# Cross attention: the exponential of six heads taken head by head on ScalarE, ten heads as before

## What was changed

The parts stay six and ten heads, and each now has banks of its own: SCORES becomes 0 to 462, 462 to 848 and 846 to 1232, so that bank 1 holds the six heads and banks 2 and 3 five heads each (386 columns with one column more than needed, which keeps the number even). For the six heads VectorE only takes the negated maximum (first_max). ScalarE then reads each head straight from bank 1, 77 columns, adds that as the bias, takes the exponential into pc, and has the engine's accumulator give the sum (sum1), six instructions in place of one. VectorE's subtraction and sum for six heads are gone; the reciprocal stays, and GpSimd's product too. The ten heads keep maximum, subtraction, exponential, sum, reciprocal and product, through views of two banks of five heads. Since ScalarE now reads bank 1, the scores wait for the exponential of the six heads of the tile before (pexp_ready) beside VectorE's subtraction of its ten heads (sc_read).

```diff
...
-    SCORES = [(c0, min(c0 + 512, HK)) for c0 in range(0, HK, 512)]
+    HEADS_A = 6
+    HEADS_B = (H1 - HEADS_A) // 2
+    SCORES = [(0, HEADS_A * C), (HEADS_A * C, (HEADS_A + HEADS_B) * C + 1), ((HEADS_A + HEADS_B) * C - 1, HK)]
     TB = S // P
     PAIRS = TB // 2
-    HEADS_A = 512 // C
     PARTS = [(0, HEADS_A), (HEADS_A, H1)]
...
             if exists(n - 1):
-                pe.wait_ge(sc_read, 2 * n)
+                pe.wait_ge(sc_read, n)
+                pe.wait_ge(pexp_ready, 2 * n - 1)
             for i, (c0, c1) in enumerate(SCORES):
...
     def dve_cross(dve):
-        def subtract_max(n, p, part):
-            h0, h1 = PARTS[part]
-            sc = PSf[:, 512 + h0 * C:512 + h1 * C].rearrange("p (h c) -> p h c", c=C)
-            pr = pc[:, p, h0 * C:h1 * C].rearrange("p (h c) -> p h c", c=C)
-            dve.wait_ge(sc_done, 2 * n + part + 1)
-            dve.tensor_reduce(mx1[:, p, h0:h1], sc, AX.X, ALU.max).then_inc(c_max, 1)
-            dve.wait_ge(c_max, 2 * n + part + 1)
-            dve.tensor_tensor(pr, sc, by_head(mx1, p, h0, h1), ALU.subtract).then_inc(sc_read, 1)
+        def first_max(n, p):
+            sc = PSf[:, 512:512 + HEADS_A * C].rearrange("p (h c) -> p h c", c=C)
+            dve.wait_ge(sc_done, 2 * n + 1)
+            dve.tensor_reduce(mx1[:, p, 0:HEADS_A], sc, AX.X, ALU.max, negate=True).then_inc(c_max, 1)
+
+        def subtract_max(n, p):
+            sc = PSf[:, 1024:1024 + 2 * 513].rearrange("p (a x) -> p a x", a=2)[:, :, 0:HEADS_B * C]
+            sc = sc.rearrange("p a (h c) -> p a h c", c=C)
+            pr = pc[:, p, HEADS_A * C:HK].rearrange("p (a h c) -> p a h c", a=2, c=C)
+            most = mx1[:, p, HEADS_A:H1].rearrange("p (a h) -> p a h", a=2)
+            dve.wait_ge(sc_done, 2 * n + 2)
+            dve.tensor_reduce(most, sc, AX.X, ALU.max).then_inc(c_max, 1)
+            dve.wait_ge(c_max, 2 * n + 2)
+            dve.tensor_tensor(pr, sc, most.unsqueeze(3).to_broadcast([P, 2, HEADS_B, C]), ALU.subtract).then_inc(sc_read, 1)
...
             dve.wait_ge(pexp_ready, 2 * n + part + 1)
-            dve.tensor_reduce(sum1[:, p, h0:h1], pr, AX.X, ALU.add).then_inc(c_sum, 1)
-            dve.wait_ge(c_sum, 4 * n + 2 * part + 1)
+            if part == 1:
+                dve.tensor_reduce(sum1[:, p, h0:h1], pr, AX.X, ALU.add).then_inc(c_sum, 1)
+                dve.wait_ge(c_sum, 3 * n + 2)
             dve.reciprocal(sum1[:, p, h0:h1], sum1[:, p, h0:h1]).then_inc(c_sum, 1)
             if part == 1:
-                dve.wait_ge(c_sum, 4 * n + 2 * part + 2)
+                dve.wait_ge(c_sum, 3 * n + 3)
                 dve.tensor_tensor(pr, pr, by_head(sum1, p, h0, h1), ALU.mult).then_inc(pnorm_ready, 1)
...
             if exists(n + 1):
-                subtract_max(n + 1, 1 - p, 0)
-                subtract_max(n + 1, 1 - p, 1)
+                first_max(n + 1, 1 - p)
+                subtract_max(n + 1, 1 - p)
                 divide_by_sum(n + 1, 1 - p, 0)
...
-        for part in range(2):
-            subtract_max(0, 0, part)
+        first_max(0, 0)
+        subtract_max(0, 0)
         cross_z_low(dve, 1, 1)
...
         def numerators(n, p, part):
-            h0, h1 = PARTS[part]
-            act.wait_ge(sc_read, 2 * n + part + 1)
-            pr = pc[:, p, h0 * C:h1 * C]
-            act.activation(pr, pr, ACT.Exp).then_inc(pexp_ready, 1)
+            if part == 0:
+                act.wait_ge(c_max, 2 * n + 1)
+                for h in range(HEADS_A):
+                    last = act.activation(pc[:, p, h * C:h * C + C], PS[:, 1, h * C:h * C + C], ACT.Exp,
+                                          bias=mx1[:, p, h:h + 1], accum_out=sum1[:, p, h:h + 1])
+                last.then_inc(pexp_ready, 1)
+            else:
+                act.wait_ge(sc_read, n + 1)
+                pr = pc[:, p, HEADS_A * C:HK]
+                act.activation(pr, pr, ACT.Exp).then_inc(pexp_ready, 1)
...
             pr = pc[:, p, h0 * C:h1 * C].rearrange("p (h c) -> p h c", c=C)
-            pool.wait_ge(c_sum, 4 * n + 2)
+            pool.wait_ge(c_sum, 3 * n + 1)
             pool.tensor_tensor(pr, pr, by_head(sum1, p, h0, h1), ALU.mult).then_inc(pnorm_ready, 1)
...
         pe.wait_ge(x3T_ready, NT)
-        pe.wait_ge(sc_read, 2 * NT)
+        pe.wait_ge(sc_read, NT)
         pe.wait_ge(const_set, 7)
...
```

## The program it belongs to

```python
q = (query @ Wq + bq).reshape(b, sq, N_HEAD, KEY_DIM)
k = (key @ Wk + bk).reshape(b, key.shape[1], N_HEAD, KEY_DIM)
v = (value @ Wv + bv).reshape(b, value.shape[1], N_HEAD, VALUE_DIM)
scores = jnp.einsum('bqhd,bkhd->bhqk', q, k) / TEMP
attn = jax.nn.softmax(scores, axis=-1)
out = jnp.einsum('bhqk,bkhd->bqhd', attn, v).reshape(b, sq, N_HEAD * VALUE_DIM)
out = out @ Wo + bo + residual
```

## Where the time went without the edit

| | |
|---|---|
| three runs, us | 933.48, 933.51, 934.38 (median 933.51) |
| profiled execution, us | 934.85 |
| its span, us | 932.9 |
| mean granted clock of TensorE | 0.956 |
| TensorE matmuls busy, us | 857.2 (92%), 4926 instructions |
| VectorE busy, us | 606.0 (65%), 1279 instructions |
| ScalarE busy, us | 406.7 (44%), 831 instructions |
| GpSimd busy, us | 240.8 (26%), 367 instructions |

### One profiled run, no edit

How to read it: one execution, slowest core, us unless ns; L and a number is a source line. 1 busy time by engine, 2 the same in 40 slices (tenths; PEclk the granted TensorE clock), 3 DMA queues, 4 the chain that set the end, 5 groups by cost and what they waited for, 6 DMA issues and landing times.

```text
span 932.9 us, 15219 instructions
## 1 busy us (share of the span) xinstructions
PE 857.2 (92%) x4926; PEld 711.3 (76%) x4927; DVE 606.0 (65%) x1279; ACT 406.7 (44%) x831; POOL 240.8 (26%) x367
## 2 busy tenths in 40 slices
PE   8968999989599998899999679999998789999996
PEld 6757888756488886646888568888887789999995
DVE  4856888748478887755776468899985713333332
ACT  2835666637467675457555123333332012232221
POOL 3653000055100000200010114555543522332231
PEclk9968999999799999999999879999999789999999
DMA  7200000000000000212000081000000454455510
GB/s 264 78 1 1 1 1 1 1 1 0 1 1 1 1 1 1 91 55 73 1 0 0 1 310 63 12 13 12 18 11 12 143 185 154 170 169 185 190 64 9
DMA packets 30250, 53.50 MB, mean 57 GB/s; under 512 B 3538, under 2 KB 21878, under 8 KB 30070
## 3 DMA queue, kind: packets, MB, share of 16 engines
q1 hardware_dynamic: 27331, 48.44, 15.3%
q0 software_dynamic: 2272, 4.21, 1.2%
q10 hardware_dynamic: 594, 0.19, 0.1%
HBM read 47.02 MB, written 5.11 MB: 56 GB/s over the span
## 4 chain that ended last, share of the span: by engine, by line
PE 70%; DVE 17%; issue 6%; ACT 5%; POOL 1%; DMA 1%; DVEq 0%; ACTq 0%; POOLq 0%
PE PS L1932 9%; PE PS L725 9%; PE PS L1943 9%; PE PS L769 7%; PE PS L1322 4%; PE PS L1190 4%; PE PS L600 3%; PE PS L782 3%; PE PS L783 3%; PE PS L1342 2%; PE PS L757 2%; DVE sum L1430 2%; PE PS L609 2%; PE PS L1333 2%; PE PS L988 2%
## 5 line engine op out<-in xcount | busy, mean ns | idle before, releaser
L856 DVE TENSOR_TENSOR PL<-PS,PH 128x512 fp32r<-128x512 f32 x144 | 98.0, 687 | 39.6 <-ACT PH L931 39.0
L931 ACT ACTIVATE PH<-PS 128x512 fp32r<-128x512 f32 x144 | 84.5, 595 | 58.6 <-PE PS L769 57.5
L769 PE MATMUL PS<-ident,prob 128*128 128x128 f32 (+1 forms) x576 | 93.0, 286 | 4.2 <-DVE PL L856 4.0
L922 ACT ACTIVATE prob<-PS,nmax 128x1101 f32<-128x1101 f32 x64 | 75.5, 1180 | 45.0 <-DVE nmax L841 29.7
L769 PEld LDWEIGHTS PS<-ident,prob 128*128 128x128 f32 (+1 forms) x576 | 67.0, 145 | 28.9 <-DVE PL L856 21.5
L1932 PEld LDWEIGHTS PS<-xeT,w 128*128 128x128 f32 x736 | 85.6, 192 | 3.5 <-issue 1.3
L725 PE MATMUL PS<-KH,QS 128*128 128x78 f32 (+1 forms) x182 | 75.2, 413 | 13.8 <-ACT prob L922 12.9
L1932 PE MATMUL PS<-xeT,w 128*128 128x128 f32 x736 | 86.1, 275 | 1.9 <-ACT xeT L1892 1.9
L1943 PE MATMUL PS<-w,hT 128*128 x368 | 83.2, 379 | 0.0
L1900 ACT ACTIVATE hT<-PS,vec 128x128 f32<-128x128 f32 x92 | 26.3, 368 | 116.5 <-PE PS L1932 116.4
L1943 PEld LDWEIGHTS PS<-w,hT 128*128 128x128 f32 x368 | 68.2, 190 | 8.5
(11 more groups left out here) (280 smaller groups left out, 1933.0 us busy)
## 6 DMA issues: line engine op xcount, KB each, us to landing
w<-in_L_ffn_W SPq DMA_DIRECT2D x31, 1024.0 KB, 4.9
XR<-in_x SPq DMA_DIRECT2D x4, 512.0 KB, 5.3
routed<-XR SPq DMA_DIRECT2D x16, 128.0 KB, 1.7
vw<-vwn SPq DMA_DIRECT2D x14, 77.0 KB
wk<-in_L_xattn_Wk SPq DMA_DIRECT2D x1, 1024.0 KB, 8.6
wv<-in_L_xattn_Wv SPq DMA_DIRECT2D x1, 1024.0 KB, 10.5
wq<-in_L_xattn_Wq SPq DMA_DIRECT2D x1, 1024.0 KB, 12.4
wo<-in_L_xattn_Wo SPq DMA_DIRECT2D x1, 1024.0 KB, 13.9
```

The lines of the kernel that those rows point to most:

```text
L769: last = pe.transpose(PS[0:key_rows(j), bank_of(m, j), s * P:s * P + P], prob[:, m % 2, s, j * P:j * P + key_rows(j)], ident[:])
L856: dve.tensor_tensor(PL[0:r, at, :], PS[0:r, bank_of(m, j), :], PH[0:r, at, :].bitcast(F32), ALU.subtract) \
L922: act.activation(prob[:, m % 2, s, :], PSf[:, at:at + KEYS], ACT.Exp, bias=nmax[:, m % 2, s:s + 1], accum_out=lsum[:, m % 3, s:s + 1]).the ...
L931: act.activation(PH[0:r, at, :], PS[0:r, bank_of(m, j), :], ACT.Copy).then_inc(tile_high, 1)
```

## Measured

The kernel needs nearly the same time, 0.19% less.

The change ran in 932.61 us (median of 14 runs, 931.41 to 935.16), the kernel before on the same chip in 934.38 us (median of 14): ratio 0.9981, 95% interval 0.9972 to 0.9990. That is 1.77 us or 0.19% less (0.9 to 2.6 us by the interval), where the forecast was 1.98 us less, and just inside the 0.2% that the prediction took as the edge of what can be told from no change. The profiled execution took 933.11 us with a span of 931.1, against 934.85 and 932.9.

A forecast was written before the change was run, and what follows sets the result against it. TensorE, busy 112.93 of 115 us in the steady cross attention, was taken as the bound, tied to the other engines by two loops. Terms -0.74 - 0.2 - 1.44 + 0.4 = -1.98 us gave a 931.5 us median, range 930.2 to 934.2.

The forecast's parts named there:

- The five late tiles: Cross attention tiles where VectorE's softmax delays TensorE: without the subtraction, 0.11 us back in three, about 0.2 in two, together 0.74.
- the first loop: TensorE turns next z, ScalarE copies zcH, VectorE makes zcL, next scores start: 10.84 us a turn, said to end last.
- The sum over ten heads: VectorE's ten-head sum starts 0.1 us earlier, no longer behind the six-head sum; counts in tiles 1 and 2, 0.2 us together.
- The score widths: TensorE's scores at 462, 386, 386 columns cost 3.92 us a tile against 4.01: 0.09 less, 1.44 us over 16 tiles.
- By columns alone: Rival: matmul time goes by columns, so the new score widths gain nothing; 933.0 us, chance 0.13.
- Tile 0: ScalarE's six heads stand behind zcH of tile 1, so the ten heads' exponential comes 0.5 us later: 0.4 us lost.
- The rest is nothing: The scores' new wait is met over 4 us earlier, views read as many elements, last tile's softmax counts nothing: 0 us.
- ScalarE's six heads: Six exponentials of 77 columns with sum reads, 0.33 to 0.35 us a head: 2.0 us a tile, bounds 1.3 and 3.1.
- ScalarE as the bound: Rival: six heads on ScalarE take longer than their room in the tiles; 3.8 us slower, 937.3 us, chance 0.13.
- More comes back: Rival: VectorE's free time removes all 2.07 us of TensorE idle in the steady part, 1.3 more; 930.2 us, chance 0.1.
- The clock comes back later: Rival: tile 0's later restart keeps TensorE at half speed 2.5 us longer, costing 1.25 us; 932.8 us, chance 0.06.

The follow-up runs named there:

- e4: The change with one wait fewer on TensorE ahead of a tile's scores (the wait for the scores read dropped): 932.18 us, ratio 0.9975 to the kernel before.
- e5: The change with the turns of x3 and z ahead of the last two value products and zcL ahead of the residual: 930.08 us, ratio 0.9943.
- e1: The kernel before with only the new score widths (462, 386, 386), VectorE keeping its subtraction and sum of six heads: 934.41 us, ratio 1.0001.
- e8: The change with the first three heads of each tile done twice on ScalarE, with a wait between: 937.06 us, ratio 1.0020 to the kernel before.
- e3: The change with tile 0's six heads ahead of zcH of tile 1 in ScalarE's order: 933.06 us, ratio 0.9984 to the kernel before.
- e7: The change with the edits of e5, e4 and e3 together: 930.40 us, ratio 0.9951 to the kernel before.
- e2: The change with banks 2 and 3 filled to 400 columns, so scores last about as long as before: 934.08 us, ratio 1.0001 to the kernel before.
- e9: The change with the wait for zcL put last of the three waits ahead of a tile's scores: 932.63 us, ratio 0.9979 to the kernel before.

## Review

### Why the prediction came out as it did

The direction and the sum held: 1.98 us less forecast, 1.77 measured, and 2.11 in the stage that it was worked out for. That the sum comes so near is in part luck. For tiles 3 to 14 it had 0.74 + 12 x 0.09 = 1.82 us, and the trace gives 1.5, chiefly for a loss at the loop's top that it put at nothing. For tiles 0 to 2 it had 0.07 (0.2 and 0.27 gained, 0.4 lost), and the trace gives 0.6, by the estimate above mostly the clock's. The median itself, 932.61 for a forecast of 931.5, is higher chiefly because the kernel before also ran higher on this chip (934.38 against 933.51). By the prediction's own terms:

- **The five late tiles** (0.74 forecast): 0.61 by the time from turn to scores. Tiles 5, 7 and 8 gave 0.54 of 0.51 forecast. Tiles 11 and 13 gave 0.03 and 0.04 in place of 0.11 each, since zcL ends 0.08 later after the turn there than in tiles 9, 10 and 12 (1.68 against 1.60); e4 and e5 keep this, so it is neither the second wait nor the softmax. The raw records of ScalarE's queue show where it comes from (start us, us, instruction, line):

```
tile 10, turn 653.44
653.856 0.385 ACTIVATE L1530 zcH, waits for the turn
tile 11, turn 664.23
664.641 0.035 ALU_OP   L1529 waits for the turn
664.721 0.384 ACTIVATE L1530 zcH
```

In tiles 11 and 13 a register instruction carries the wait for the turn and zcH starts 0.08 behind it, as on TensorE in e4. The kernel before has the same there (666.932 and 667.012). So the step that failed is the 1.74 of tile 10, which the sum took as what is left in tile 11: the first loop of tiles 11 and 13 was 0.08 longer already, and only 0.03 to 0.04 of their 0.11 was lateness.

- **The sum over ten heads** (0.2 in tiles 1 and 2): the sum starts 0.03 us after its exponential's end in place of 0.13 to 0.14, and from the maximum over ten heads to the next scores tiles 1 and 2 each take about 0.1 less.
- **The score widths** (0.09 a tile): 386 columns took 0.174 to 0.176 and 462 took 0.203 to 0.213, by tile, where 0.176 and 0.209 were forecast from rows of 256 and 512. In tiles 3 to 14 the work up to the turn is 0.10 shorter on average, 0.03 to 0.06 in tiles 3 to 7 and 0.11 to 0.16 after them: in tiles 3 to 7 the 386 columns took 0.176 and the 512 of before 0.230, later 0.174 and 0.232; why stays open. By columns alone, the rival, it would not have moved. The gap that the Trainium skill, "TensorE: Matmul & The Clock Gate", section Back-to-back issue gap, gives for an isolated matmul of 386 columns is 386/2.4 + 2.5 ns, 0.163 us (an estimate); the measured 0.174 lies above it, as the rows of before did for other widths. This term was sized well but stood on an unspoken condition: added as if it were free of the others, it is only worth its size where the late tiles are gone, as e1 shows.
- **Tile 0** (0.4 lost): 0.29 lost. The six heads took 1.80 us to the start of the next exponential and not the 2.0 taken, and the ten heads' exponential was 0.32 late and not 0.5.
- **"The rest is nothing"** failed in one place. The prediction found that the new wait of the scores is met 4 us earlier and costed it at nothing; the wait itself costs 0.09 us in the three tiles at the loop's top, 0.27 in all, as e4 shows, since a register instruction then stands behind the wait for zcL.
- **ScalarE's six heads** (2.0 us in a tile): 1.95. ScalarE's busy time rose by 21.9 us and not by some 40; the page of the profile counts overlapping records once, and 16 x 1.95 less the 9.4 of the exponential of 462 columns taken out is 21.8 of it. The error was to count an exponential and the read of its sum one after the other there, while the sum used their overlap.

Of the rivals, ScalarE as the bound is excluded for the change itself outside tile 0: it waits 0.24 us for VectorE in tile 11, 0.79 in tile 10 and 0.15 at the least, in tile 7. e8 shows that it begins to decide when the six heads take 1.1 us more. "More comes back" is out too: TensorE kept 1.02 of the 2.07 idle us, because the first loop holds the tile, as the prediction argued; e5 takes that loop away and the idle time is gone. "The clock comes back later" did not happen in the change: the clock was back 3.11 us after the restart, and the scores of tile 1 took 4.37 us to the last matmul's start against 4.72. But in e3 and e7 they took 4.70 and 4.68 under the same order on TensorE, so tiles 0 and 1 vary by 0.3 us each from one execution to another, and the 0.6 that tiles 0 to 2 gave is in good part chance. In e8, which restarts 1.4 us later than the change after tile 0's first scores, it did happen and cost 1.2 us, near the 1.25 that the prediction had put as its price.

### What to carry to other kernels

When two loops through several engines are nearly as long as each other, a cut in one is worth little until the other is cut as well: find the second loop in the trace of before, and price the pair. Taking work from an engine that is busy 90% of a stage gave back only what was late there, here 0.6 us for 20 us of passes; with the turns moved ahead the same change took 5.4 us from the stage (165.39 to 159.96) and not 2.1. And a wait added on the engine that sets the end has a price of its own even when it is met in advance, if its instruction stands behind the wait that ends last: look at the queue as compiled, not at the program's order.

### What was not expected of the hardware

- Each instruction that stands in TensorE's queue between the wait for zcL and the scores costs about 0.09 us, whether it works out a register or only waits: 0.05 to 0.06 us from zcL's end to the scores with none of them, 0.13 to 0.15 with one, 0.22 to 0.26 with two. One such instruction ahead of zcH cost ScalarE 0.08 us in tiles 11 and 13.
- Matmuls of fp32r at the full clock, one after another: 0.11 us at 208 columns, 0.118 at 256, 0.174 to 0.176 at 386, 0.183 at 400, 0.203 to 0.213 at 462, 0.229 to 0.233 at 512. Three parts of nearly even width are cheaper than two full ones and a short one, at nearly the same number of columns.
- An exponential of 77 columns with its sum is recorded as 0.33 and 0.21 us, yet ScalarE starts the next head after 0.30. The Trainium skill, "ScalarE: Activation LUTs", section What ACT_TABLE_LOAD costs, gives 280 ns and 0.833 ns a column where the bias is a column of its own; by that an exponential of 77 columns is 0.344 us (an estimate), and the trace's 0.32 to 0.35 agree.
- The first scores after the long wait ahead of tile 0 took 6.0 to 6.1 us to their last matmul in the change, e1, e2, e4 and e5, and 6.4 in e3, e7, e8 and e9. The granted clock tells the two apart: after the first matmul it stayed at 0.50, the 1.2 GHz level, for 4.7 to 4.9 us in the former and for 5.5 to 5.6 in the latter, and was 1.00 behind that. The change, e4 and e5 have the same program on TensorE up to there as e3, e7, e8 and e9; no run here tells what sets the moment.
